# Output product after attention: GpSimd makes seven weight pairs and loads the row tiles into four buffers

**Profiler page.** How to read it: one execution, slowest core, us unless ns; L and a number is a source line. 1 busy time by engine, 2 the same in 40 slices (tenths; PEclk the granted TensorE clock), 3 DMA queues, 4 the chain that set the end, 5 groups by cost and what they waited for, 6 DMA issues and landing times.

```text
span 1355.1 us, 32829 instructions
## 1 busy us (share of the span) xinstructions
PE 1253.7 (93%) x12984; PEld 818.3 (60%) x12984; DVE 1060.2 (78%) x1646; ACT 975.6 (72%) x1715; POOL 833.2 (61%) x828
## 2 busy tenths in 40 slices
PE   4999997999999999999999999999999997789997
PEld 2555544666667667666766666676676765334443
DVE  5765525999999999999999999999999998523221
ACT  6655626888988888888888888898898988411120
POOL 0124406888878787888788877888888880121211
PEclk9999997999999999999999999999999999999999
DMA  7121015899998999899799999999898899699995
GB/s 278 37 97 63 31 63 134 142 189 166 167 184 154 190 159 185 166 168 178 151 187 179 164 179 162 174 159 184 180 158 163 156 175 200 146 220 238 247 240 110
DMA packets 560648, 221.05 MB, mean 163 GB/s; under 512 B 504752, under 2 KB 540080, under 8 KB 559600
## 3 DMA queue, kind: packets, MB, share of 16 engines
q1 hardware_dynamic: 549072, 191.42, 74.6%
q0 software_dynamic: 11424, 27.54, 8.0%
HBM read 52.17 MB, written 25.17 MB: 57 GB/s over the span
## 4 chain that ended last, share of the span: by engine, by line
PE 38%; DVE 22%; ACT 9%; issue 8%; DMA 4%; POOL 2%; SPq 1%; ACTq 0%; DVEq 0%; POOLq 0%
DVE shift_sb L1233 8%; DVE prob_hl_sb L1239 8%; PE proj L923 6%; DMA prob_t_sb<-prob_hl_sb 3%; ACT prob_hl_sb L1074 3%; PE score_long L937 3%; PE flip L950 3%; PE score_long L938 3%; PE score_long L939 3%; PE score_long L1016 2%; PE score_long L1018 2%; PE score_long L1017 2%; PE acc L969 2%; PE acc L971 2%; PE acc L970 2%
## 5 line engine op out<-in xcount | busy, mean ns | idle before, releaser
L1239 DVE TENSOR_TENSOR prob_hl_sb<-prob_long_sb,prob_hl_sb 128x1024 f16<-128x1024 f32 (+3 forms) x256 | 360.5, 1408 | 0.0
L1233 DVE TENSOR_REDUCE shift_sb<-score_long 128x1 f32<-128x1024 f32 (+3 forms) x256 | 260.2, 1017 | 35.0 <-PE score_long L940 34.6
L1066 ACT ACTIVATE prob_long_sb<-score_long,shift_sb 128x1024 f32<-128x1024 f32 (+3 forms) x256 | 245.5, 959 | 55.4 <-DVE shift_sb L1233 54.6
L1074 ACT ACTIVATE prob_hl_sb<-prob_long_sb 128x1024 f16<-128x1024 f32 (+3 forms) x256 | 231.2, 903 | 0.0
L1186 POOL TENSOR_TENSOR qf_res<-qf_res,cosT_res 64x512 f32<-64x512 f32 x124 | 189.5, 1528 | 8.5
L1190 POOL TENSOR_TENSOR qf_res<-qf_res,rot_res 64x512 f32<-64x512 f32 x124 | 186.0, 1500 | 9.5
L937 PE MATMUL score_long<-key_hi_res,qh_res 128*128 128x512 f16 (+3 forms) x512 | 176.7, 345 | 3.7 <-PEq L47 3.3
L971 PE MATMUL acc<-ch_res,prob_t_sb 128*128 128x65 f16 x1664 | 178.2, 193 | 0.0
L970 PE MATMUL acc<-cl_res,prob_t_sb 128*128 128x64 f16 x1664 | 178.0, 192 | 0.0
L969 PE MATMUL acc<-ch_res,prob_t_sb 128*128 128x65 f16 x1664 | 177.8, 194 | 0.0
L938 PE MATMUL score_long<-key_lo_res,qh_res 128*128 128x512 f16 (+3 forms) x512 | 174.7, 341 | 0.0
(11 more groups left out here) (250 smaller groups left out, 3228.2 us busy)
## 6 DMA issues: line engine op xcount, KB each, us to landing
rot_res<-qf_res POOLq DMA_DIRECT2D x256, 64.0 KB, 3.2
kept_o<-o_sb SPq DMA_DIRECT2D x32, 512.0 KB, 4.2
wo_sb<-wo SPq DMA_DIRECT2D x16, 512.0 KB, 4.4
qf_res<-kept_o SPq DMA_DIRECT2D x14, 512.0 KB, 6.6
prob_t_sb<-prob_hl_sb SPq DMA_TRANSPOSE x286, 4.5
x_sb<-x SPq DMA_DIRECT2D x4, 1024.0 KB, 7.2
y_sb<-x SPq DMA_DIRECT2D x16, 256.0 KB, 3.2
kept_y<-y_sb SPq DMA_DIRECT2D x16, 256.0 KB, 2.0
```

The lines of the kernel that those rows point to most:

```text
L1066: nc.scalar.activation(prob[kind][:, s % 2, 0:width(s, kind)], score_of(s, kind), ACT.Exp, bias=shift[:, s % (2 * WIN), kind:kind + 1], sc ...
L1074: nc.scalar.activation(prob_hl[:, s % NHL, 0:n], prob[LONG][:, s % 2, 0:n], ACT.Copy).then_inc(hi_ready, 1)
L1233: nc.vector.tensor_reduce(shift[:, s % (2 * WIN), kind:kind + 1], score_of(s, kind), AX.X, ALU.min).then_inc(shift_ready[kind], 1)
L1239: nc.vector.tensor_tensor(prob_hl[:, s % NHL, n:2 * n], prob[LONG][:, s % 2, 0:n], prob_hl[:, s % NHL, 0:n], ALU.subtract).then_inc(lo_rea ...
```

**Old kernel.**

| what | value |
|---|---|
| device time, median of 3 | 1358.83 us |
| profiled execution, its own time | 1357.25 us |
| its span in the trace | 1355.1 us |
| busy: PE, DVE, ACT, POOL | 1253.7, 1060.2, 975.6, 833.2 us |
| POOL busy, 1130 to 1150 us | 0.00 us |
| DVE busy, 1130 to 1150 us | 19.07 us |
| PE busy, 1250 to 1350 us | 94.18 us, granted clock 1.00 |
| DMA busy share, 1250 to 1350 us | 0.96 |
| POOL's 128x512 f32 subtraction to f16 (L1172) | 1168 ns mean |
| matmul of a row tile, from one to the next | 0.216 us; 48 take 10.35 us |

**Task.**

```python
xn = layernorm(x)
q = (rms(xn @ wq_a.T) @ wq_b.T).reshape(b, s, 32, 128 + 64)      # rope on the last 64
kv = xn @ wkv_a.T
kv_up = (rms(kv[..., :64]) @ wkv_b.T).reshape(b, s, 32, 256)     # k_nope, v
scores = (q_nope . k_nope + q_pe . k_pe) / sqrt(192), causal
o = (softmax(scores) . v).reshape(b, s, 32 * 128)
x + o @ wo.T + (silu(x1) * x2) @ w3.T + b3
```

**Change tried.** GpSimd makes both halves of pairs 0 to 6, as soon as the scale is known; ScalarE and VectorE make pairs 7 to 15, in a changed order, with the first unit between them. The row tiles have four buffers (the old two and those of the keys) in place of two, their loads are issued by GpSimd, up to four tiles ahead, and the first ones sooner. One store of `o` goes ahead of a turn.

```diff
+    POOL_PAIRS = 7
-        even_o, odd_o = qf[:].rearrange("p c h t -> p c (h t)"), [
-            flat(a[:, 0:2, :], "p r t").bitcast(F32) for a in (qh, ql)]
+        halves = lambda a: [a[:, 0:PG * P], a[:, PG * P:]]
+        o_tiles = [halves(flat(qf[:], "p c h t")), [flat(a[:, 0:2, :], "p r t").bitcast(F32) for a in (qh, ql)],
+                   halves(flat(key_hi[:], "p k t").bitcast(F32)), halves(flat(key_lo[:], "p k t").bitcast(F32))]
...
         def o_of(t, g):
-            return even_o[:, g, :] if t % 2 == 0 else odd_o[g]
+            return o_tiles[t % 4][g]
         def o_in(t, g):
-            return (one_in[g], 16) if t == 1 else (tile_in[t % 2][g], 16 * (t // 2))
+            return (one_in[g], 16) if t == 1 else (tile_in[t % 4][g], 16 * ((t + 2) // 4))
@@ SP
             for s in range(STEPS):
                 w, u = s // WIN, s % WIN
+                if s == STEPS - 3:
+                    store(w - 1)
                 turn(s)
...
-                if u == LAG and w >= 1:
+                if u == LAG and 1 <= w < WINS - 1:
                     store(w - 1)
-            def load_tile(i):
-                b, at = i // ST, slice(i % ST * P, (i % ST + 1) * P)
-                if b == 1:
-                    sp.wait_ge(o_out[1], 16 * (WINS // 2))
-                for g in range(G):
-                    sp.dma_start(o_of(i, g).rearrange("p (q c) -> p q c", c=P),
-                                 scr["o"][g * PG:(g + 1) * PG, b, :, at].rearrange("q p c -> p q c")
-                                 ).then_inc(tile_in[i % 2][g], 16)
-            sp.wait_ge(back_mm, CHUNKS)
-            load_tile(2)
             for i in range(1, NT):
                 for g in range(G):
                     turn_unit(G * (i - 1) + g)
                 if i == 2:
                     store(WINS - 1)
-                if i + 2 < NT:
-                    load_tile(i + 2)
@@ PE, first_sums
-                    pe.wait_ge(wol_ready, p + 1)
+                    if p < POOL_PAIRS:
+                        pe.wait_ge(pool_wol, p + 1)
+                    else:
+                        pe.wait_ge(wol_ready, p - POOL_PAIRS + 1)
@@ ACT, after the last step
-            for p in range(CP):
+            out_high(POOL_PAIRS)
+            high_short(STEPS - 1)
+            for p in range(POOL_PAIRS + 1, PAIRS // 2 + 2):
                 out_high(p)
-            high_short(STEPS - 1)
-            for p in range(CP, 3 * PAIRS // 4):
+            unit_high(0)
+            for p in range(PAIRS // 2 + 2, 3 * PAIRS // 4):
                 out_high(p)
             back_high(CHUNKS - 1)
             for p in range(3 * PAIRS // 4, PAIRS):
                 out_high(p)
-            for v in range(UNITS):
+            for v in range(1, UNITS):
                 unit_high(v)
@@ POOL
+            def out_pair(p):
+                nc.gpsimd.tensor_scalar(wo_out[:, p, :], wo_out[:, p, :], inverse[:], None, ALU.mult).then_inc(pool_scaled, 1)
+                pool.wait_ge(pool_scaled, p + 1)
+                nc.gpsimd.tensor_copy(woh[:, p, :], wo_out[:, p, :]).then_inc(pool_woh, 1)
+                pool.wait_ge(pool_woh, p + 1)
+                nc.gpsimd.tensor_tensor(wol[:, p, :], wo_out[:, p, :], woh[:, p, :], ALU.subtract).then_inc(pool_wol, 1)
+            def load_tile(i):
+                b, at = i // ST, slice(i % ST * P, (i % ST + 1) * P)
+                if i < 4:
+                    pool.wait_ge(score_mm[SHORT], STEPS)
+                    pool.wait_ge(o_out[0], 16 * (WINS // 2))
+                elif i == 4:
+                    pool.wait_ge(back_mm, CHUNKS)
+                else:
+                    pool.wait_ge(ol_ready, G * (i - 4))
+                if b == 1:
+                    pool.wait_ge(o_out[1], 16 * (WINS // 2))
+                for g in range(G):
+                    pool.dma_start(o_of(i, g)..., scr["o"]...).then_inc(tile_in[i % 4][g], 16)
...
+            pool.wait_ge(wo_ready, WINS)
+            pool.wait_ge(scale_ready, 2)
+            for p in range(POOL_PAIRS):
+                if p == 4:
+                    pool.wait_ge(score_mm[SHORT], STEPS - WIN)
+                    load_first(1, 0, 0, PG, one_in[0])
+                out_pair(p)
             pool.wait_ge(o_out[0], 16 * (WINS // 2))
             load_first(0, 1, PAIRS - 1, PAIRS, last_in)
-            pool.wait_ge(score_mm[SHORT], STEPS - WIN)
-            load_first(1, 0, 0, PG, one_in[0])
             load_first(1, 1, PG, PAIRS, one_in[1])
+            load_tile(2)
+            load_tile(3)
             pool.wait_ge(b3_in, 16)
             add_bias(0)
             add_bias(1)
+            load_tile(4)
             for i in range(NT):
                 pool.wait_ge(y_ready, i + 1)
                 pool.dma_start(io["out"][:, i, :], y[i % 2]).then_inc(stored, 16)
+                if 5 <= i + 4 < NT:
+                    load_tile(i + 4)
                 pool.wait_ge(stored, 16 * (i + 1))
@@ DVE
             def out_low(p):
-                dve.wait_ge(woh_ready, p + 1)
+                dve.wait_ge(woh_ready, p - POOL_PAIRS + 1)
...
                 if s == STEPS:
-                    for p in range(CP):
-                        out_low(p)
+                    low_long(s - 1)
+                    out_low(POOL_PAIRS)
+                    low_short(s - 1)
                 if t >= 0 and t % 2 == 1:
                     outputs(t)
-                if 1 <= s <= STEPS:
+                if 1 <= s < STEPS:
                     low_short(s - 1)
                     low_long(s - 1)
...
                 if s == STEPS:
-                    for p in range(CP, 3 * PAIRS // 4):
+                    for p in range(POOL_PAIRS + 1, 3 * PAIRS // 4):
                         out_low(p)
+                    unit_low(0)
                 if s == STEPS + 2:
                     for p in range(3 * PAIRS // 4, PAIRS):
                         out_low(p)
-                    for v in range(G):
-                        unit_low(v)
+                    unit_low(1)
```

More of the change, by code:

```diff
@@ L750, in attention @@
             sem(n) for n in ("osq_ready", "norm_mm", "size_ready", "scale_ready", "set_ready"))
-        woh_ready, wol_ready = sem("woh_ready"), sem("wol_ready")
+        woh_ready, wol_ready, pool_scaled, pool_woh, pool_wol = (
+            sem(n) for n in ("woh_ready", "wol_ready", "pool_scaled", "pool_woh", "pool_wol"))
         first_in, second_in, last_in, back_mm, bh_ready, bl_ready = (
@@ L754, in attention @@
         one_in = [sem(f"one_in{g}") for g in range(G)]
-        tile_in = [[sem(f"tile_in{j}{g}") for g in range(G)] for j in range(2)]
+        tile_in = [[sem(f"tile_in{j}{g}") for g in range(G)] for j in range(4)]
         sum_in, b3_in, y_init = [sem("sum_in0"), sem("sum_in1")], sem("b3_in"), sem("y_init")
@@ L1204, in add_bias @@
                 nc.gpsimd.tensor_tensor(y[i % 2], y[i % 2], b3, ALU.add).then_inc(y_init, 1)
+            def out_pair(p):
[16 more added lines that the diff above has]
+                for g in range(G):
+                    pool.dma_start(o_of(i, g).rearrange("p (q c) -> p q c", c=P),
+                                 scr["o"][g * PG:(g + 1) * PG, b, :, at].rearrange("q p c -> p q c")
+                                 ).then_inc(tile_in[i % 4][g], 16)
             pool.wait_ge(ql_ready, 4 * WINS)
```

**Estimate beforehand.** The last 200 us, the output product, were taken as bound by TensorE's waits for weight halves, late tile inputs and the transpose chain. Gains of 8, 8 and up to 2 us, less about 3, gave 15 us: 1344 us, range 1336 to 1355.

**Outcome.** The kernel now needs 2.3% more time.

| | before | after |
|---|---|---|
| median of 4 runs | 1358.59 us | 1393.43 us (1389.11 to 1399.0) |
| ratio | | 1.0233, 95% interval 1.0167 to 1.0298 |
| profiled execution, span | 1355.1 us | 1397.2 us |
| finish of tile 0, start | 1176.43 us | 1166.61 us |
| finish of tile 1, start | 1190.01 us | 1201.88 us |

The kernel became slower by 2.3%. The profiled execution after is the slowest of its four, so the 43.6 us between the last finishes overstate the 34.8 us of the medians.

The account below looks back on a forecast made before the run.

Parts of the forecast that it names:

- Weights: End of attention: seven of sixteen weight pairs on GpSimd (25 us), nine on VectorE (6.7 us); tile 0 ends about 8 us earlier.
- Buffers: Tiles 1 to 3: with inputs loaded early, tile 3 starts about 22 us after tile 0, not 30.4; another 8 us.
- The deduction for traffic: Last attention steps and first transposes: about 3 us off the 18 us gained, for GpSimd beside VectorE and three tiles' loads.
- The steady pace: Later row tiles: finish-to-transpose chain gives (10.35 + 11.2) / 2 = 10.8 us a tile against 11.0; up to 2 us gained.
- The way to the other side: Row loads from a second queue slow transpose pairs to 13 us: period 12.8, time 1369 us; slower by over 1%, 0.08.

**Why the prediction was wrong: the price of the second queue.**

I forecast 1344 us (1336 to 1355) and gave slower by over 1% a chance of 0.08; measured were 1393.43 us. The main cause of the measured outcome is that the loads of the row tiles went from SP's queue, where they stood in one sequence with the DMA transposes (the turns), to GpSimd's. With this alone undone, and the weight part and the four buffers kept, the kernel took 1345.6 us, 48 us less. On GpSimd's queue the row loads slow two things that TensorE needs. A turn lands 8.8 us after its issue (median) where it was 5.7, one of the first after 31 us, and TensorE waits 55 us for turns where it was 11.5. And the load of the `y` rows of a tile to come (the y load, on GpSimd's queue all along) takes up to 12.8 us where it took some 4.

The difference between the two profiled executions adds up: tile 0 was finished 9.8 us earlier, from there to tile 1 it took 21.7 us more, and the fourteen tiles after that took 31.7 us more: together the 43.6 us between the last finishes (34.8 us by the medians).

- **Weights.** I expected 25 us of GpSimd's work for seven pairs, 6.7 us of VectorE's for nine, and tile 0 done 8 us earlier, at 1166. GpSimd took 29 us (1122.3 to 1151.7; its scaling took 1.6 to 2.9 us, not 1.17), VectorE 7.9 us, and tile 0's finish began at 1166.6, 9.8 us earlier. The step held, but the closeness is partly luck: in two other kernels that are the same up to there it began at 1170.3 and 1173.3. With the weight part, the new order and tile 1's early loads alone the kernel took 1346.0 us, a ratio of 0.9898 (0.9866 to 0.9931) to the kernel before. That is all the gain that any run had; no run separates the seven pairs from the order.
- **Buffers.** I expected another 8 us because tiles 1 to 3 have their inputs early, and read ScalarE's 14.4 us wait for the load of tile 3 as a part of the delay. The reading was wrong: with loads from SP, four buffers against two measured 1345.6 against 1346.0 us. Before the change the chain from tile 0's finish to tile 3 goes over SP's own program, which took 8.9 us to issue the two turns of tile 2, and not over that load. With two buffers and the loads on SP, but the weights early and the first unit (half the rows of tile 1) split and turned early (first turn issued at 1166.1 instead of 1174.5), tile 3 already follows tile 0 after 33.0 us instead of 40.4. So most of the 8 us came, and not by the buffers.
- **The deduction for traffic.** This is the step that failed, the price of the second queue. From the 18 us I took "about 3, for GpSimd running beside VectorE in the last steps and three tiles of loads beside the first transposes". The loads cost some 22 us there: from the finish of tile 0 to that of tile 1 it was 35.3 us, against 13.6 before. With 2 MB of them held back until tile 1 was turned, it was 9.8 us.
- **The steady pace.** This is the same step failing again, and it cost more. I put the second queue at nothing here and carried on 10.8 us a tile from a chain whose transposes share a queue with the row loads (with 11.2 us in the sum where the rows give 10.9, which moves the pace by 0.15 us). It was 13.5 us (tiles 1 to 15) against 11.25 before; with the loads back on SP 10.9 us. The profile before showed a DMA share of 0.96 over the last 100 us and 1.10 from 1210 to 1310 us: with so little idle time on the DMA engines, a less efficient mix was likely to lengthen the tile, and I did not price it.
- **The way to the other side.** I named it, "row loads from a second queue slow every transpose pair to 13 us", period 12.8, time 1369, and priced it at 0.08 since the worst pair seen was 10.55. But each pair that I had seen was in one queue with the loads; no row showed the two apart, so 10.55 bounded nothing.
- **What I did not see.** The result's stores and the y loads are on GpSimd's queue too. Behind 1 MB of row loads a y load took 11.7 us instead of some 4, and GpSimd, waiting for it in order, came to 16 us from store to store. In the changed kernel the chain that ended last goes round this cycle for 150 us, from tile 1 to tile 12. But taking it away does not help, for the slow turns stand right behind it: with only the y loads put ahead of the row loads the kernel took 1388.0 us and the chain went over transposes of 10 to 23 us; with stores and y loads moved to ScalarE's queue it took 1402.5 us, over transposes of 14 to 17 us. Either of the two holds the tile at over 13 us, and both come from the one move.

How GpSimd's queue does this is shown in part. A second queue as such costs little: with the row loads on ScalarE's queue the kernel took 1362.2 us, and the time from tile 0's finish to the last was 172.1 us, against 167.3 us with SP's and 224.5 us with GpSimd's. What differs in the records is the packet: 3.6 KB for row loads on GpSimd's queue, 0.5 KB on ScalarE's, beside transposes of 0.25 KB. The y traffic had packets of 3.3 KB on GpSimd's queue all along and did no such harm; what rose is the amount on that queue, from 4.98 to 11.08 MB in 100 us. The Trainium skill, in "DMA: Bandwidth & Descriptors", section "Queues, rings and completion order", says that each DMA engine goes round the queues that have work for it and drains a whole packet from one before it turns to the next. If its packets are those of the profile, an estimate by that rule is that a row load on GpSimd's queue gets about fourteen bytes for each byte of a transpose, on ScalarE's two; the traces agree in direction. No run changed the packet size alone, so that part is an explanation and not shown; nor is it known what else GpSimd's descriptors may cost.

**What to carry to other kernels.**

In this kernel, with DMA transposes on the critical path and the DMA share near one, the bulk loads belonged in the same queue, between the transposes; on GpSimd's queue a transfer that was hidden in a sequence became a competitor. Where a kernel looks like this, try the queue by itself before building on it. Before moving transfers to a queue, list what else is on it and who waits for that in order; here it was the y load and the store. When a cycle that held the chain is removed and the time stays, look for the one behind it: here two limits of over 13 us a tile stood side by side. An idle time of 14 us before a load is worth nothing until it is seen who waits for that engine next: two extra buffers bought 0.4 us, which is nothing within the intervals.

**What the runs showed of the hardware.**

- The split costs throughput, not only latency. In the same 100 us stretch (1210 to 1310 us), rows and transposes in one queue moved 239 to 244 GB/s, rows on ScalarE's queue 219, and rows on GpSimd's 171 to 192 in the six kernels that have them there, all at a DMA busy share of 1.03 to 1.12.
- The Trainium skill, in "DMA: Bandwidth & Descriptors", section "Issuing engines are not separate DMA queues", says that issuing DMAs from several engines at once saves only the time that the sequencer takes to issue them. Here it lost time: from tile 0 to tile 15 the traces show 5 us more on ScalarE's queue and 57 us more on GpSimd's than on SP's.
- A single transpose of 128x2048 f16 landed as late as 31.0 us after its issue, with 2 to 3 MB of row loads in flight; the shortest took 4.3 us. SP's sequencer was held, too: issuing one transpose took it up to 20.7 us, where it was at most 8.5 before.
- The stall also cost clock: TensorE was busy 1.5 of the 22 us from 1168 to 1190, and its granted clock stood at 0.55 there (near its 1.2 GHz level), where it was 1.00 before.
